# Attention values of blocks 2 and 3 asked for at tiles 9 and 13 in a fused four-layer kernel

## The chip, the cores and the metric

The kernel runs on one core of a Trainium2 chip, as one program. The core has five engines that run side by side and meet only at semaphores: PE (TensorE, the matrix engine), DVE (VectorE), ACT (ScalarE), POOL (GpSimd) and SP (SyncE, which here only waits and issues DMAs). Data come from HBM by DMA. The metric is the device time of one execution in microseconds (us).

## The reference, cut to what matters

There are 2048 tokens (32 sequences of 64) of 256 channels, and four layers in a row: a retention-like cross attention, a mixture of 16 experts (6 chosen), an ordinary cross attention with 16 heads of 16 channels, and a second mixture (4 chosen, and a shared expert). The change lies in the third layer, whose keys and values are both the input `ctx_2048`:

```python
scores = jnp.einsum('bhqd,bhkd->bhqk', qh, kh) / math.sqrt(hd)
scores = jnp.where(causal[None, None], scores, jnp.asarray(MASKED_BIAS, scores.dtype))
attn = jax.nn.softmax(scores, axis=-1)
out = jnp.einsum('bhqk,bhkd->bhqd', attn, vh)
...
x = x + _L0_xattn_ref(_layernorm(x, axis=-1), ctx_2048, ctx_2048, ...)
x = x + _L0_ffn_ref(_layernorm(x, axis=-1), ...)
x = x + _L1_xattn_ref(_layernorm(x, axis=-1), ctx_2048, ctx_2048)
x = x + _L1_ffn_ref(_layernorm(x, axis=-1), ...)
```

## The kernel before

Each engine has its own instruction stream, written out by hand, and nothing reorders it. The third layer treats the tokens in 16 tiles of 128 (numbered 0 to 15), that is, in four blocks of four tiles. On PE a loop runs over i = 0 to 17. Iteration i does, in this order:

- the scores of tile i (line 1735, with a mask product on line 1732 ahead of each half), which wait for the keys of that tile and signal `s_done`, twice for each tile;
- the transposes of the normalised tile i + 1, from which its queries are made (line 1409, `psum<-ident,xn`);
- the products of tile i - 2 with its values, called PV below (line 1764), which wait for the values (`vals_in`) and for the transposed probabilities (`pT_evac`), and signal `pv_done`;
- the transposes of the probabilities of tile i - 1 (line 1778).

From i = 7 on, steps of the next layer's router are put between these (line 1409 with `row_buf`, lines 1427 to 1430, line 1473).

The other engines follow. DVE takes each tile's scores from PSUM (line 1322) and their maxima (line 1327), divides the finished PV by its row sums (lines 1332 and 1334, `orec` and `onorm`), and takes in the results of the layer before for a tile some way ahead (`take_sums`, line 1301). POOL subtracts the maxima (line 692) and adds the attention to x (line 679). ACT does the exponentials (line 904) and copies the transposed probabilities (line 894).

The values come in four pieces of the input `in_vals`, one for each block of four tiles. Those of block 0 go to a buffer of their own (`vals_early`) long before the attention, with the semaphore `vals_in[0]`. Those of blocks 1, 2 and 3 go to three separate parts of one buffer (`vals`, which the trace calls arena), 1088 KB each, and all three count on one semaphore, `vals_in[1]`. Each transfer adds 16 to it. The kernel before lets every PV from tile 4 on wait for 48, that is, for all three.

SP issues the transfers, in the order of its stream. In the loop below, `load_keys(t)` for t from 7 on waits until the scores of tile t - 2 are done (two key buffers are used in turn), `load_sums` asks for two pieces of 128 KB for one tile, and at t = 7 the three slabs of the next layer's shared expert (384 KB each) are asked for once PV of tile 3 is done. A transfer of keys has 1024 KB.

```python
for t in range(5, NT):
    load_keys(t)
    if t == 7:
        sp.wait_ge(pv_done, TPB)
        for m in range(SHARED_SLABS):
            sp.dma_start(w_raw[:, m, :], w1_d[m]).then_inc(slab_in, 16)
    if t - 4 < NBLK:
        load_values(t - 4)
    if t + 6 < NT:
        load_sums(t + 6)
sp.wait_ge(att_added, NT)
```

Here NT is 16 and TPB and NBLK are 4. After the loop SP waits for the last tile's attention to be added, and asks for the experts of the second mixture.

Of the kernel before, what the change touches and what calls it, by code (L numbers as in the profile page):

```python
# [37 lines left out]
NBLK = TOK // BLK  # L38
TPB = BLK // P
# [37 lines left out]
PIECES = 4  # L77
# [6 lines left out]
def retention_mixture_layers(nc, x_d, ctxT_d, keys_d, vals_d, wh_d, wg_d, wo_d, gamma_d, beta_d, router_d,  # L84
# [5 lines left out]
    with ExitStack() as ctx:  # L90
# [3 lines left out]
        def sem(name):  # L94
            return ctx.enter_context(nc.semaphore(name))
# [165 lines left out]
        def stage_of(j, i):  # L261

            return i - TPB * j - ROUTE_FROM
# [27 lines left out]
        def pair_bank(t):  # L291
# [8 lines left out]
        vals_in = [sem(f"vals_in{b}") for b in range(2)]  # L300
# [3 lines left out]
            for n in ("var_ready", "rstd_ready", "xn_ready", "tr_done", "tr_evac"))  # L304
# [18 lines left out]
            pT_evac, pv_done, att_added = (sem(n) for n in (  # L323
                "s_done", "s_evac", "smax_ready", "shifted",
                "probs_ready", "pT_done", "pT_evac", "pv_done", "att_added"))
# [37 lines left out]
        def key_slot(t):  # L363

            return t if t < 4 else 2 * (t % 2)

        def keys_loaded(t):

            return 16 * PIECES if t < 2 else 16 if t < 4 else 16 * (t // 2 + (PIECES - 1) * (1 - t % 2))
# [10 lines left out]
        def at_least(eng, semaphore, value):  # L380

            if not isinstance(value, int) or value > 0:
                eng.wait_ge(semaphore, value)
# [4 lines left out]
        def _(sp):  # L388
# [78 lines left out]
            def load_keys(t):  # L467
                if t > 3:
                    sp.wait_ge(s_done, DK * (2 * t - 7 if t < 6 else t - 1))
                sp.dma_start(keys_at(t), keys_d[t]).then_inc(keys_in[key_slot(t)], 16)  # L470

            def load_values(b):
                n = B // NBLK
                sp.dma_start(vals[:, n * b:n * (b + 1)], vals_d[b]).then_inc(vals_in[1], 16)
# [28 lines left out]
            def load_sums(t):  # L503
                u, row = (t - TPB) % RING, slice(P * (t - TPB), P * (t - TPB + 1))
                at_least(sp, summed, t - TPB - RING // 2 + 1)
                sp.dma_start(x[:, t, :], sums_d[0][row, :]).then_inc(sums_in[u % (RING // 2)], 16)
                for n in range(1, SUMS):
                    sp.dma_start(sums[:, u, n - 1, :], sums_d[n][row, :]).then_inc(sums_in[u % (RING // 2)], 16)
# [10 lines left out]
# [3 lines that stand above are left out]
                    sp.wait_ge(pv_done, TPB)  # L522
                    for m in range(SHARED_SLABS):
                        sp.dma_start(w_raw[:, m, :], w1_d[m]).then_inc(slab_in, 16)
                if t - 4 < NBLK:
                    load_values(t - 4)
                if t + 6 < NT:
                    load_sums(t + 6)
            sp.wait_ge(att_added, NT)
# [873 lines left out]
        def _(pe):  # L1403
            def transposes(ln, t):

                pe.wait_ge(xn_ready[ln], t + 1)
                at_least(pe, tr_evac[ln], t if ln else t - 3)
                for k in range(DK):
                    last = pe.transpose(tr_bank(ln, t)[:, P * k:P * (k + 1)],
                                        xn_of(ln, t)[:, P * k:P * (k + 1)], ident[:])  # L1410
                last.then_inc(tr_done[ln], 1)
# [55 lines left out]
            def places_of(ln, j):  # L1467
                pe.wait_ge(mask_ready, nth(ln, j))
                at_least(pe, idx_ready, nth(ln, j) - 1)
                out = place_at(ln, j)  # L1470

                def add(to, lhsT, what, start=False, stop=False):
                    return pe.matmul(to, lhsT, what, start=start, stop=stop, skip_group_check=True)

                add(out, ones, bases.unsqueeze(1).broadcast_to([P, TPB, E]), start=True)
                for t in range(TPB if ln == 1 else 0, TPB * j):
                    add(out, ones, mask[:, t].unsqueeze(1).broadcast_to([P, TPB, E]))
                for i in range(TPB - 1):
                    add(out[:, i + 1:], ones,
                        mask[:, TPB * j + i].unsqueeze(1).broadcast_to([P, TPB - 1 - i, E]))  # L1480
                add(out, upto, mask[:, TPB * j:TPB * (j + 1)], stop=True).then_inc(place_done, 1)
# [16 lines left out]
            for t in range(NT):  # L1498
                transposes(0, t)
                if t % TPB == TPB - 1:  # L1500

                    j = t // TPB
# [211 lines left out]
            for i in range(NT + 2):  # L1714
                stages = [(j, stage_of(j, i)) for j in range(NBLK - 1)]
                for j, m in stages:
                    if m == 6:
                        pe.wait_ge(att_norm, i - 2)
                        places_of(3, j)
                    if m in (1, 2):  # L1720
                        pe.wait_ge(tr_evac[2], min(i + 1, NT))
                        transposes(3, TPB * j + 2 * (m - 1))
                if i < NT:
                    p = i % 2
                    pe.wait_ge(keys_in[key_slot(i)], keys_loaded(i))
                    keys = keys_at(i).rearrange("p (g b n) -> p g b n", g=DK, b=2)
                    pe.wait_ge(tr_evac[2], i + 1)
                    for g in range(DK):
                        if i >= 2:
                            pe.wait_ge(s_evac, DK * (i - 2) + g + 1)  # L1730
                        out = bank[4 + 2 * p + g]
                        pe.matmul(out, identb[:], cbig[:], start=True, stop=False, skip_group_check=True)
                        for b in range(2):
                            q = slice(S * b, S * (b + 1))
                            last = pe.matmul(out[q], q_t[:, p, g, q],
                                             keys[:, g, b], start=False, stop=True,
                                             skip_group_check=True)
                        last.then_inc(s_done, 1)

                sent = max([0] + [TPB * j + min(2 * m, TPB) - (m < 3) for j, m in stages if m >= 1])  # L1740
                at_least(pe, tr_evac[3], sent)
                if i + 1 < NT:
                    transposes(2, i + 1)
                for j, m in stages:
                    if m in (2, 3):
                        pe.wait_ge(att_norm, i - 2)
                        for t in range(2 * (m - 2), 2 * (m - 2) + 2):
                            logits(3, TPB * j + t)
                if i >= 2:
                    j = i - 2  # L1750
                    p = j % 2
                    pe.wait_ge(vals_in[min(j // TPB, 1)], 16 * PIECES if j < TPB else 16 * (NBLK - 1))
                    pe.wait_ge(pT_evac, j + 1)
                    at_least(pe, att_norm, j)
                    shifts = sum(m >= 4 for _, m in stages)
                    if shifts > 0:
                        pe.wait_ge(z_ready, NBLK + shifts)
                    placed_blocks = sum(m >= 6 for _, m in stages)
                    if placed_blocks > 0:
                        pe.wait_ge(idx_ready, NBLK - 1 + placed_blocks)  # L1760
                    for b in range(2):
                        for n in range(PAIRS):
                            q = slice(P * n + S * b, P * n + S * (b + 1))
                            last = pe.matmul(bank[1][S * b:S * (b + 1), VW * n:VW * (n + 1)], probsT[:, p, q],
                                             (vals_early if j < TPB else vals)[:, 2 * j + b, n, :], start=True, stop=True)
                    last.then_inc(pv_done, 1)
                for j, m in stages:
                    if m in (1, 2):
                        pe.wait_ge(tr_evac[2], min(i + 2, NT))
                        transposes(3, TPB * j + 2 * (m - 1) + 1)  # L1770
                if 1 <= i <= NT:
                    j = i - 1
                    p = j % 2
                    at_least(pe, pT_evac, j)
                    for n in range(PAIRS):
                        if n % 4 == 0:
                            pe.wait_ge(probs_ready, DK * j + n // 4 + 1)
                        last = pe.transpose(bank[2 + n // 4][:, P * (n % 4):P * (n % 4 + 1)],
                                            probs[:, p, P * n:P * (n + 1)], ident[:])
                    last.then_inc(pT_done, 1)  # L1780
# [208 lines left out]
```

## Time and profile before

| what | us |
|---|---|
| median of three runs | 872.19 |
| the three runs | 863.18, 872.19, 878.41 |
| the profiled execution | 863.34 |
| its span, first to last instruction | 861.2 |
| PE busy in the span | 736.9 (86%) |
| DVE busy | 514.3 (60%) |
| ACT busy | 439.6 (51%) |
| POOL busy | 525.3 (61%) |

The rows are those of one execution, the profiled one. The third layer's attention lies between about 440 and 582 us of its span. The time ahead of and behind the span is 863.34 - 861.2 = 2.1 us. A row of the timeline says when a group of equal instructions began, how long it took, what it wrote and read, and in brackets how long the engine had been idle before it and what ended that idleness.

### The profile page before, as it was taken

Reading aid. Unit: us, or ns where it says so; the run is one execution under the profiler, and the core shown is the slowest. Engines: PE = TensorE matmul, PEld = TensorE weight load, DVE = VectorE, ACT = ScalarE, POOL = GpSimd, SP = SyncE. Lnnn points to the kernel's source line nnn. Section 1 sums busy time; section 2 is a strip of 40 time slices with the busy share of each in tenths; the row PEclk is TensorE's granted clock in tenths of the full one; section 3 lists DMA queues with packets and bytes.
Section 4 is the critical chain, followed back from the end, with each engine's and each line's share of the span. In section 5 each row is a group of like instructions: output and inputs, shape, how many; then the busy total and the mean of one; then the engine's idle time right before and its main releaser. Section 6 shows DMA issues by size and latency. Waiting matters only on the chain. (4 is left out here: it accounts for less than half of the span.)

```text
span 861.2 us, 19920 instructions
## 1 busy us (share of the span) xinstructions
PE 736.9 (86%) x5066; PEld 628.3 (73%) x5085; DVE 514.3 (60%) x1403; ACT 439.6 (51%) x1074; POOL 525.3 (61%) x512
## 2 busy tenths in 40 slices
PE   5986779999699999999978687769787999999980
PEld 2665658878598999999935454558676889999980
DVE  5374757799487555455448468735647865555541
ACT  4145356555377666566634355225235866666650
POOL 3087627778446777677655445567771667777753
PEclk9998979999889999999979798958999999999995
DMA  9800027898457888988769642219864768888896
GB/s 304 265 8 25 25 82 278 302 306 305 172 99 108 124 167 127 166 125 139 127 159 370 249 148 98 92 69 356 324 235 138 111 101 124 125 124 125 124 240 152
DMA packets 118952, 144.68 MB, mean 168 GB/s; under 512 B 34976, under 2 KB 102176, under 8 KB 116640
## 3 DMA queue, kind: packets, MB, share of 16 engines
q1 hardware_dynamic: 88416, 101.59, 38.3%
q0 software_dynamic: 30432, 41.83, 27.7%
q8 instruction: 50, 0.82, 0.4%
q14 instruction: 54, 0.44, 0.2%
HBM read 91.07 MB, written 57.31 MB: 172 GB/s over the span
## 5 line engine op out<-in xcount | busy, mean ns | idle before, releaser
L660 POOL DMA_INDIRECT sums<-ys,meta x87 | 134.9, 1550 | 78.0 <-ACT ys L884 42.1
L660 POOL DMA_INDIRECT last<-ys,meta x79 | 124.1, 1571 | 80.6 <-ACT ys L884 56.0
L636 POOL DMA_INDIRECT region<-row_buf,place_idx x136 | 141.1, 1037 | 41.1 <-issue 40.7
L1415 PE MATMUL psum<-experts_hi,xTe_hi 128*128 x332 | 123.4, 372 | 9.2 <-issue 4.5
L1275 DVE TENSOR_TENSOR xTe_lo<-psum,xTe_hi 128x256 fp32r<-128x256 f32 x166 | 70.2, 423 | 99.4 <-ACT xTe_hi L864 99.2
L884 ACT ACTIVATE ys<-psum,meta 128x256 f32<-128x256 f32 x166 | 78.7, 474 | 63.9 <-PE psum L1417 53.3
L1415 PE MATMUL psum<-experts_hi,hTe_hi 88*128 x332 | 107.7, 324 | 1.9 <-DVE hTe_lo L1292 1.8
L1416 PE MATMUL psum<-arena,xTe_hi 128*128 x332 | 107.9, 325 | 0.0
L1417 PE MATMUL psum<-experts_hi,xTe_lo 128*128 x332 | 107.8, 325 | 0.0
L1417 PE MATMUL psum<-experts_hi,hTe_lo 88*128 x332 | 93.6, 282 | 0.0
L1416 PE MATMUL psum<-arena,hTe_hi 88*128 x332 | 93.2, 281 | 0.0
L869 ACT ACTIVATE work<-psum 128x176 f32<-128x176 f32 x166 | 52.8, 318 | 75.0 <-PE psum L1417 71.9
L1286 DVE TENSOR_TENSOR work<-work,psum 128x176 f32<-128x176 f32 x166 | 55.7, 336 | 54.4 <-ACT work L869 54.4
L1415 PEld LDWEIGHTS psum<-experts_hi,xTe_hi 128*128 128x128 f32 x332 | 62.9, 190 | 17.2 <-issue 16.0
L1292 DVE TENSOR_TENSOR hTe_lo<-psum,hTe_hi 88x256 fp32r<-88x256 f32 x166 | 69.7, 420 | 3.9 <-ACT hTe_hi L876 3.8
L1665 PE MATMUL psum<-ident,xg 128*128 128x128 f32 x332 | 64.7, 276 | 7.6 <-DMA meta<-region 7.6
L864 ACT CAST xTe_hi<-psum 128x256 fp32r<-128x256 f32 x166 | 60.6, 365 | 11.4 <-PE psum L1665 9.5
L1415 PEld LDWEIGHTS psum<-experts_hi,hTe_hi 88*128 88x128 f32 x332 | 62.6, 189 | 3.8 <-issue 3.7
L1690 PE MATMUL psum<-ident,work 128*88 128x128 f32 x332 | 63.5, 273 | 0.2 <-DVE work L1286 0.2
L1416 PEld LDWEIGHTS psum<-arena,xTe_hi 128*128 128x128 f32 x332 | 63.4, 191 | 0.1
L1417 PEld LDWEIGHTS psum<-experts_hi,xTe_lo 128*128 128x128 f32 x332 | 63.2, 190 | 0.0
L1416 PEld LDWEIGHTS psum<-arena,hTe_hi 88*128 88x128 f32 x332 | 63.0, 190 | 0.0
(276 smaller groups left out, 1779.4 us busy)
## 6 DMA issues: line engine op xcount, KB each, us to landing
xg<-region SPq DMA_DIRECT2D x166, 128.0 KB
arena<-in_wexp SPq DMA_DIRECT2D x32, 608.0 KB, 5.7
arena<-in_keys SPq DMA_DIRECT2D x13, 1024.0 KB, 5.0
w_raw<-in_w SPq DMA_DIRECT2D x25, 384.0 KB, 4.5
region<-xn SPq DMA_DIRECT2D x32, 144.0 KB
arena<-in_vals SPq DMA_DIRECT2D x3, 1088.0 KB, 9.3
meta<-region SPq DMA_DIRECT2D x166, 1.0 KB
last<-in_pad SPq DMA_DIRECT2D x1, 2176.0 KB, 16.9
```

Source lines behind the costliest of these rows:

```text
L636: pool.indirect_dma_start(region_d[layer], bass.IndirectOffsetOnAxis(ap=place_idx[:, t, k:k + 1], axis=0), row_buf[:, t, :], None).then_in ...
L660: pool.indirect_dma_start(by_parity[layer], bass.IndirectOffsetOnAxis(ap=meta[:, i % META, 0:1].bitcast(U32), axis=0), ys[:, i % YS, :], N ...
L864: act.copy(xTe_hi[:, (i + 1) % 2], bank[(i + 1) % 2][:, 0:D]).then_inc(xt_hi, 1)
L884: act.activation(ys[:, j % YS], bank[6 + j % 2][:, 0:D], ACT.Copy, scale=meta[:, j % META, 1:2]).then_inc(ey_evac, 1)
L1275: dve.tensor_tensor(xTe_lo[:, (i + 1) % 2], bank[(i + 1) % 2][:, 0:D], xTe_hi[:, (i + 1) % 2].bitcast(F32), ALU.subtract).then_inc(xt_evac, 1)
L1286: dve.tensor_tensor(he[:, i % 2], sge[:, i % 2], bank[2 + i % 2][:, HID:2 * HID], ALU.mult).then_inc(eh_ready, 1)
L1292: dve.tensor_tensor(hTe_lo[0:HALF_HID, j % 2], bank[4 + j % 2][0:HALF_HID, 0:D], hTe_hi[0:HALF_HID, j % 2].bitcast(F32), ALU.subtract).the ...
L1415: pe.matmul(out, a[0], b[0], start=start, stop=False)
L1416: pe.matmul(out, a[0], b[1], start=False, stop=False)
L1417: return pe.matmul(out, a[1], b[0], start=False, stop=stop)
L1665: last = pe.transpose(bank[t % 2][:, P * k:P * (k + 1)], xg[:, t % XG, P * k:P * (k + 1)], ident[:])
L1690: last = pe.transpose(bank[4 + j % 2][0:HALF_HID, P * k:P * (k + 1)], he[:, j % 2, HALF_HID * k:HALF_HID * (k + 1)], ident[:])
```

## The change

`load_values(b)` is now called at t = 5, 9 and 13 for b = 1, 2 and 3, and no more at t = 5, 6 and 7. For b = 2 and b = 3 SP waits first until PV of tiles 4 and 8 is done. PV of tile j now waits for 16, 32 or 48 on `vals_in[1]`, for blocks 1, 2 and 3.

```diff
@@ SP
-                if t - 4 < NBLK:
-                    load_values(t - 4)
+                if t % TPB == 1:
+                    b = t // TPB
+                    if b > 1:
+                        sp.wait_ge(pv_done, TPB * (b - 1) + 1)
+                    load_values(b)
                 if t + 6 < NT:
                     load_sums(t + 6)
@@ PE
-                    pe.wait_ge(vals_in[min(j // TPB, 1)], 16 * PIECES if j < TPB else 16 * (NBLK - 1))
+                    pe.wait_ge(vals_in[min(j // TPB, 1)], 16 * PIECES if j < TPB else 16 * (j // TPB))
```

SP's stream at tiles 6, 7 and 8, before; L470 are the keys, L474 the values, L506 and L508 the two pieces of a tile's sums, L524 the slabs:

```order
L470 DMA arena<-in_keys 128x2048 [waits s_done]
L474 DMA arena<-in_vals 128x2176
L506 DMA x<-sums 128x256 [waits summed]
L508 DMA arena<-sums 128x256
L470 DMA arena<-in_keys 128x2048 [waits s_done]
L524 DMA w_raw<-in_w 128x768 [waits pv_done]
L524 DMA w_raw<-in_w 128x768 x2
L474 DMA arena<-in_vals 128x2176
L506 DMA x<-sums 128x256 [waits summed]
L508 DMA arena<-sums 128x256
L470 DMA arena<-in_keys 128x2048 [waits s_done]
```

The same place after:

```order
L470 DMA arena<-in_keys 128x2048 [waits s_done]
L506 DMA x<-sums 128x256 [waits summed]
L508 DMA arena<-sums 128x256
L470 DMA arena<-in_keys 128x2048 [waits s_done]
L524 DMA w_raw<-in_w 128x768 [waits pv_done]
L524 DMA w_raw<-in_w 128x768 x2
L506 DMA x<-sums 128x256 [waits summed]
L508 DMA arena<-sums 128x256
L470 DMA arena<-in_keys 128x2048 [waits s_done]
```

The two transfers of values are gone from between the keys of tile 6 and those of tile 8. SP's stream from tile 9 to the end of the loop, before:

```order
L470 DMA arena<-in_keys 128x2048 [waits s_done]
L506 DMA x<-sums 128x256 [waits summed]
L508 DMA arena<-sums 128x256
L470 DMA arena<-in_keys 128x2048 [waits s_done] x6
L418 DMA arena<-in_wexp 128x1216 [waits att_added]
```

And after:

```order
L470 DMA arena<-in_keys 128x2048 [waits s_done]
L474 DMA arena<-in_vals 128x2176 [waits pv_done]
L506 DMA x<-sums 128x256 [waits summed]
L508 DMA arena<-sums 128x256
L470 DMA arena<-in_keys 128x2048 [waits s_done] x4
L474 DMA arena<-in_vals 128x2176 [waits pv_done]
L470 DMA arena<-in_keys 128x2048 [waits s_done] x2
L418 DMA arena<-in_wexp 128x1216 [waits att_added]
```

The values of block 2 now stand behind the keys of tile 9 and ahead of the last sums, those of block 3 between the keys of tiles 13 and 14. The streams of PE, DVE, ACT and POOL hold the same instructions in the same order; on PE only the count waited for on `vals_in[1]` differs.

## Rows read from the trace of the kernel before

**Rows 1.** The page: busiest engine, and the clock granted in 40 slices of the span

```profile
PE 736.9 (86%) x5066; PEld 628.3 (73%) x5085; DVE 514.3 (60%) x1403; ACT 439.6 (51%) x1074; POOL 525.3 (61%) x512
PEclk9998979999889999999979798958999999999995
```

**Rows 2.** Waits of PE in 440 to 600 us: total, times, longest us

```profile
PE psum L1409 <- issue: 8.1, 1, 8.1
PE psum L1764 <- DMA arena<-in_vals: 7.0, 1, 7.0
```

**Rows 3.** Timeline of PE, iterations 5 to 7: start us, us, what

```profile
469.59 1.85 PE L1764 MATMUL psum<-vals_early,work 128*64 128x34 f32 x32
471.37 1.09 PE L1778 MATMUL psum<-ident,work 128*128 128x128 f32 x8
472.61 1.08 PE L1735 MATMUL psum<-arena,q_t 128*64 128x512 f32 x4
...
474.95 0.44 PE L1409 MATMUL psum<-ident,xn 128*128 128x128 f32 x2
482.38 3.23 PE L1764 MATMUL psum<-arena,work 128*64 128x34 f32 x32 [6.99 <-DMA arena<-in_vals]
485.54 1.97 PE L1778 MATMUL psum<-ident,work 128*128 128x128 f32 x8
487.69 1.08 PE L1735 MATMUL psum<-arena,q_t 128*64 128x512 f32 x4 [0.18 <-issue]
```

**Rows 4.** Timeline of SP, 430 to 620 us: its DMA issues

```profile
455.15 0.46 SPq L474 DMA_DIRECT2D arena<-in_vals  x1
...
469.33 0.33 SPq L470 DMA_DIRECT2D arena<-in_keys  x1
471.47 1.53 SPq L524 DMA_DIRECT2D w_raw<-in_w  x3
473.05 0.71 SPq L474 DMA_DIRECT2D arena<-in_vals  x1
...
475.06 0.45 SPq L470 DMA_DIRECT2D arena<-in_keys  x1
...
490.14 0.33 SPq L470 DMA_DIRECT2D arena<-in_keys  x1
```

**Rows 5.** Line 474, all three transfers of values: time from issue to landing

```profile
DMA to landing us min/median/max: 8.7/9.3/9.7
```

**Rows 6.** Line 474 from 470 us on, the values of block 3 alone

```profile
DMA to landing us min/median/max: 9.3/9.3/9.3
```

**Rows 7.** Line 470, the 14 transfers of keys in 425 to 600 us

```profile
DMA to landing us min/median/max: 4.7/5.3/10.4
```

**Rows 8.** Windows of 6 us: engines' busy time, granted clock, DMA share, GB/s

```profile
466.00:472.00 6.00, 5.85 (x56) 3.62 (x56) 5.18 (x14) 2.92 (x5) 4.04 (x4) 1.00 1.02 399
476.00:482.00 6.00, 0.00 (x0) 0.00 (x0) 0.59 (x1) 0.77 (x2) 1.87 (x2) 0.60 1.04 422
482.00:488.00 6.00, 5.44 (x42) 4.99 (x45) 2.22 (x7) 0.45 (x1) 1.39 (x4) 0.55 0.36 137
```

**Rows 9.** Timeline of DVE: the division after PV of tiles 3 and 4

```profile
471.48 0.26 DVE L1332 RECIPROCAL orec<-psum 128x16 f32<-128x16 f32 x1 [0.58 <-PE psum L1764]
...
475.90 0.69 DVE L1327 TENSOR_REDUCE smax<-work 128x8 f32<-128x512 f32 x1
485.65 0.26 DVE L1332 RECIPROCAL orec<-psum 128x16 f32<-128x16 f32 x1 [9.05 <-PE psum L1764]
```

**Rows 10.** Timeline of PE: scores of tiles 8 and 11, PV of tiles 8 and 12

```profile
493.63 1.08 PE L1735 MATMUL psum<-arena,q_t 128*64 128x512 f32 x4
...
513.52 1.85 PE L1764 MATMUL psum<-arena,work 128*64 128x34 f32 x32
...
517.86 1.08 PE L1735 MATMUL psum<-arena,q_t 128*64 128x512 f32 x4
...
547.54 1.85 PE L1764 MATMUL psum<-arena,work 128*64 128x34 f32 x32
```

**Rows 11.** Timeline of POOL: the attention of the last tile is added

```profile
581.18 0.72 POOL L679 TENSOR_TENSOR x<-x,onorm 128x256 f32<-128x256 f32 x1 [4.62 <-DVE onorm L1334]
```

## The prediction

> **What bounds the kernel now.** I read the page first: PE is busy for 86% of the span, far ahead of the others, and its clock is below full in several slices [rows 1]. So time is won where PE idles. The waits of PE in the stretch of the third layer's attention come next. The second longest is the one that the change names: PE stands 7.0 us, once, in front of a PV (line 1764), for the values [rows 2]. The longest (8.1 us) comes 80 us later and has to do with the router's tiles; the change doesn't touch it. The timeline shows where the wait lies [rows 3]. In iteration 5 PE goes from PV of tile 3 straight on to the scores of tile 6 at 472.61. It is through with the query transposes at 474.95 + 0.44 = 475.4, and PV of tile 4 begins only at 482.38. What it waits for is not its own block's transfer. The values of block 1 were issued at 455.15 [rows 4], and the slowest of the three transfers took 9.7 us [rows 5], so they were there by 464.9, over 10 us early. The last of the three was issued at 473.05 [rows 4], because it stands behind the slabs that wait for PV of tile 3, and took 9.3 us [rows 6]: 473.05 + 9.3 = 482.35, just ahead of 482.38. Block 1's product waits for block 3's values.
>
> Is the wait on the path? In 476 to 482 us PE does nothing at all, DVE works 0.59 us, ACT 0.77 and POOL 1.87 [rows 8]. Nobody catches up on anything, so when PE goes on, all of them go on 7 us late. DVE's own wait at that place is 9.05 us, against 0.58 a tile before [rows 9].
>
> **Part 1, the wait removed.** What is late next for PV of tile 4, once the values count by block? Its other conditions (the transposed probabilities of tile 4, the division of tile 3, which DVE began at 471.48 [rows 9]) come from work of iteration 5, and were all met when the same step ran in iteration 5 without a wait. So PV begins at 475.4: minus 7.0 us.
>
> The stall has a tail. The granted clock is 1.00 in 466 to 472 us, and 0.60 and 0.55 in the two windows of the stall and behind it, which is PE falling to the lower of its two levels (1.2 of 2.4 GHz) after it had stood idle [rows 8]. At that level PV takes 3.23 us instead of 1.85 and the transposes of probabilities 1.97 instead of 1.09 [rows 3]: 1.38 + 0.88 = 2.26 us. The scores of tile 7 then run at full speed again (1.08 us). Sum: 6.99 + 2.26 = 9.25 us. A second way to count gives the same: from the scores of tile 6 to those of tile 7 it is 487.69 - 472.61 = 15.08 us. The tiles before them have a pitch that I take from the same step plus work: 474.95 + 0.44 - 472.61 = 2.78 us to the end of the transposes, then 1.85 + 1.09 us, some 5.7 us in all. The difference is 9.4 us. I take **9.3 us**, and the scores of tile 7 at 487.69 - 9.3 = 478.4.
>
> **Part 2, what SP issues until tile 8.** The values of blocks 2 and 3 no longer stand ahead of the keys of tiles 7 and 8 and the sums of tiles 12 and 13. This can only bring those earlier. The keys of tile 7 were issued at 469.33 [rows 4]; a median transfer of keys takes 5.3 us and the slowest 10.4 [rows 7], so they land at 474.6, needed at 478.4. The keys of tile 8 go out at 475.06 minus the 0.4 us or so that SP saves. They are needed at 493.63 - 9.3 = 484.3 [rows 10]. At the median they land at 480; even with the 10.4 us of the fullest queue they land at 485.1, which would give a new wait of 0.8 us. I take 0, since 1088 KB at the 422 GB/s of that window [rows 8], 2.6 us, have left the queue in front of them, and keep 0.8 for the range.
>
> **Part 3, what is added.** At t = 9 SP has two waits now: the keys of tile 9 wait for the scores of tile 7, as before (they went out at 490.14 [rows 4], now at 480.8), and the values of block 2 wait for PV of tile 4, which by part 1 ends at 475.4 + 1.85 = 477.2. That is met 3.6 us earlier, so the new wait costs nothing and holds up nothing queued behind it (the sums of tile 15, the keys of tile 10). The same at t = 13: the keys wait for the scores of tile 11, which end at 517.86 + 1.08 - 9.3 = 509.6, and PV of tile 8 ends at 513.52 + 1.85 - 9.3 = 506.1 [rows 10]. Do the values come in time? Block 2: issued at 481.2, landed at 490.9 at the slowest rate of rows 5, needed by PV of tile 8 at 513.52 - 9.3 = 504.2: 13 us to spare. Block 3: issued at 510.0, landed at 519.7, needed at 547.54 - 9.3 = 538.2: 18 us to spare. The moved transfers push back the keys behind them by no more than 2.6 us, and those have a whole tile's time. Their queue is free there: the DMA share in 482 to 488 us is 0.36, where it is 1.04 in the stall [rows 8]. Cost: 0.
>
> Here the Trainium skill gives another price for a transfer. Its page DMA: Bandwidth & Descriptors, section "Anatomy of one DMA — SWDGE (gpsimd) path", has a fit of about 2.0 us plus the bytes at 436 GB/s. By it, as an estimate, 1088 KB would take 4.6 us, block 3's values would be there at 477.6, and the stall to be removed would be 2.2 us and not 7.0. The trace doesn't agree: 9.3 us here, behind a queue that is full (share 1.04), and PE's own wait of 6.99 us ends when they land.
>
> **Part 4, what lies behind.** The 9.3 us must get through to the end. Everything that PE waits for later in this layer hangs on PV through DVE and POOL, whose streams are unchanged, and moves along with it. The experts of the second mixture are asked for when POOL has added the last tile (581.18 [rows 11]), so those 16 transfers start 9.3 us earlier as well. No load that PE waits for was asked for ahead of the stall at a fixed time. So the whole gain is carried on, except where DVE had profited from the pause: it enters tile 7 rested, and without the stall it enters as it did tile 6, with 0.58 us to spare per tile [rows 9]. Its extra work for the router comes in iterations 8 and 9. I bound that loss by 0 and 2 us.
>
> **Sum.** 861.2 + 2.1 = 863.3 us for the profiled execution, minus 9.3 = **854.0 us**. The median of the three runs (872.19) is 8.9 us above that execution. The four executions that I have (863.18, 863.34, 872.19, 878.41) have a mean of 869.3, and nothing tells where the next one falls. I set the prediction against that mean: 869.3 - 9.3 = **860 us**. The gain is 1.1%; two per cent, about what a measurement of this kernel can tell from no change, would be 17 us.
>
> **The rivals.**
>
> *A part comes back.* DVE, or the keys of tile 8, stops PE again in tiles 7 to 9. For it: DVE is busy 5.18 of 6 us in 466 to 472 us [rows 8], the least spare of all engines but PE. A wait of PE also costs clock, as 2.26 us for 6.99 shows. Against it: the scores of tile 6 followed the work of iteration 5 without a wait [rows 3], with the same work on DVE. Price: 0.8 us for the keys, up to 2 for DVE, and a dip of up to 2.3 us; the gain would be 4 to 6 us, own execution 857 to 859, against the mean 863 to 865.
>
> *One stall is traded for two* (the side of slower). Values of blocks 2 and 3 are now asked for late, and PV of tiles 8 and 12 each could wait as PV of tile 4 did. The point from which it decides: block 2's values would have to land after 504.2, 23 us after their issue, and to eat the gain after 513.5, 32 us; block 3's after 28 us. The slowest of this kind took 9.7. Price, if both stalls were as long as the old one: -9.3 + 18.6 = 9.3 us more, 872.6 for the own execution, 879 against the mean.
>
> *The change doesn't do what it says.* PV of tile 4 could be held up by something else that ended at about the same time, hidden behind the last semaphore. For it: a wait for several semaphores shows only the last. Against it: the busy times of DVE, ACT and POOL in the window, and DVE's wait on PE and not the other way round. Price: no change, 863 for the own execution and 869 against the mean.
>
> *It gives more.* The queue is full from 466 to 482 us; without the two transfers keys and sums come earlier. But PE waited for none of them there, so more than 1 us beyond the sum needs a wait that the rows don't show. Own execution 850 to 852.
>
> **How the numbers follow.** The forecast (gain 7 to 10 us) has 0.76, a part coming back 0.12, more 0.04, no effect 0.04, two stalls 0.04. The range must also take in the spread of the executions: the lowest (863.18) minus 9.3 and 2 more gives 852; the highest (878.41) minus 9.3 gives 869, and the mean without any gain is 869 too, so I set 870 as the upper end and 851 as the lower. The chance of more than 2% faster is small by the mechanism, but the shown spread is itself 1.8%, and a median of low executions (854) would stand 2.1% under 872.19: 0.11. Slower by over 2% needs the two stalls and an unlucky draw: 0.02. Within 2%: 0.87.
>
> **What would show it.** In the profile after, PV of tile 4 begins within 0.5 us of the end of the query transposes, takes 1.85 us, and the granted clock stays at 1.00 there; the scores of tile 7 follow those of tile 6 by 5.7 to 6 us; PE has no wait for `in_vals`; block 2's values are issued right after the keys of tile 9; the last addition of POOL comes near 572 us and the span is near 852. I am wrong if PE waits for keys or for DVE in iterations 6 to 9 for more than 2 us in all, or if the end of the attention moves by less than 7 us.

## The result, and the profile after

The changed kernel has a median of 859.77 us over four runs (854.87 to 866.37), the kernel before 871.74 over four (863.18 to 878.41). All ratios here are taken from the fast runs alone (some executions are over 1.5% slower than the fastest of the same kernel), so they aren't the quotients of the medians beside them. The ratio is 0.988, with a 95% interval of 0.9835 to 0.993: 6 to 14 us less, clear of noise and within 2%. A second comparison on another occasion (the first of the experiments below) gave 856.43 against 869.64 us, ratio 0.986 (0.981 to 0.990). The 9.3 us forecast are a ratio of 0.989, within both intervals.

The page of the profile after answers to [rows 1]. PE has the same share of the span as before (86%), though 10.0 us more of busy time, and the clock is below 9 tenths in 10 of the 40 slices, as before.

```profile
PE 746.9 (86%) x5085; PEld 633.2 (73%) x5085; DVE 514.0 (59%) x1403; ACT 439.5 (51%) x1074; POOL 525.4 (61%) x512
...
PEclk9998979999899999999979996759898999999995
```

The waits of PE in 440 to 600 us, answering to [rows 2] (total, times, longest), have no `in_vals` any more; the longest stands as it was.

```profile
PE psum L1412 <- issue: 8.1, 1, 8.1
PE psum L1412 <- DVE x_lo L1002: 5.1, 3, 2.2
```

Next come the rows that answer to [rows 3], in the timeline of PE through iterations 5 to 7 (line numbers are 3 higher now). The columns are start, duration, what, and the idle time before it.

```profile
471.41 1.85 PE L1767 MATMUL psum<-vals_early,work 128*64 128x34 f32 x32
473.19 1.09 PE L1781 MATMUL psum<-ident,work 128*128 128x128 f32 x8
...
474.42 1.08 PE L1738 MATMUL psum<-arena,q_t 128*64 128x512 f32 x4
...
476.76 0.44 PE L1412 MATMUL psum<-ident,xn 128*128 128x128 f32 x2
477.13 1.85 PE L1767 MATMUL psum<-arena,work 128*64 128x34 f32 x32
478.91 1.09 PE L1781 MATMUL psum<-ident,work 128*128 128x128 f32 x8
...
480.15 1.08 PE L1738 MATMUL psum<-arena,q_t 128*64 128x512 f32 x4
```

PV of tile 4 now begins as the query transposes end, at full speed, and the scores of tile 7 follow those of tile 6 by 5.73 us, not 15.08. The windows that answer to [rows 8] (length, busy us of PE, its weight loads, DVE, ACT and POOL, the granted clock, DMA share, GB/s) have no hole and no fallen clock:

```profile
471.00:477.00 6.00, 6.00 (x56) 3.55 (x54) 5.24 (x13) 2.57 (x5) 3.86 (x6) 1.00 0.80 285
477.00:483.00 6.00, 6.00 (x57) 3.49 (x55) 5.17 (x13) 3.44 (x7) 5.15 (x10) 1.00 0.92 352
483.00:489.00 6.00, 6.00 (x57) 3.62 (x57) 5.17 (x13) 4.23 (x9) 2.77 (x4) 1.00 0.86 304
```

SP's issues, answering to [rows 4], show the new places: block 2's values right behind the keys of tile 9, block 3's behind those of tile 13, and the first expert load, which comes when the attention is finished.

```profile
455.21 0.45 SPq L474 DMA_DIRECT2D arena<-in_vals  x1
...
482.60 0.33 SPq L470 DMA_DIRECT2D arena<-in_keys  x1
482.98 1.13 SPq L474 DMA_DIRECT2D arena<-in_vals  x1
...
510.27 0.78 SPq L474 DMA_DIRECT2D arena<-in_vals  x1
...
574.37 13.93 SPq L418 DMA_DIRECT2D arena<-in_wexp  x16
```

POOL adds the last tile at 573.61, which answers to 581.18 in [rows 11]:

```profile
573.61 0.73 POOL L682 TENSOR_TENSOR x<-x,onorm 128x256 f32<-128x256 f32 x1 [4.62 <-DVE onorm L1337]
```

One thing in this profile runs against the result. Its span is 864.2 us, 3 us *more* than before, though the attention ended over 7 us earlier. So in this one execution some 10 us more than before went by behind the attention. Whether the change does that was the first question for the experiments.

### The profile page after: what moved, and what is told of

It reads as the page before. It is cut to its first block and busy times, and to the rows that moved or that the text cites. A ratio compares the mean times of both kernels' runs of the same rounds, so it can differ in the third digit from the quotient of the medians.

```text
span 864.2 us, 19939 instructions
## 1 busy us (share of the span) xinstructions
PE 746.9 (86%) x5085; PEld 633.2 (73%) x5085; DVE 514.0 (59%) x1403; ACT 439.5 (51%) x1074; POOL 525.4 (61%) x512
## 5 line engine op out<-in xcount | busy, mean ns | idle before, releaser
L1668 PE MATMUL psum<-ident,xg 128*128 128x128 f32 x332 | 64.8, 277 | 6.8 <-DMA meta<-region 6.8
```

What stands on the lines that cost most here:

```text
L1668: last = pe.transpose(bank[t % 2][:, P * k:P * (k + 1)], xg[:, t % XG, P * k:P * (k + 1)], ident[:])
```

## The experiments

Each kernel was run beside the kernel before; the ratios are to that.

**The change once more.** No edit.

> The changed kernel once more, for a second profile and a closer ratio. Theory (the stall in front of the first product of block 1 goes, with its tail at the lower clock, 9.3 us): ratio 0.989 (0.984 to 0.993); in the trace the products of tile 4 start within 0.5 us of the end of the query transposes of tile 7 and take 1.85 us. From the scores of tile 4 to the first expert load it should take about 9.3 us less than before (before: 461.16 to 581.93, 120.8 us). The first profile of the changed kernel had a span of 864.2 us, 3 us more than before, although the attention ended 7.6 us earlier; rival A (the change costs time in the second mixture in every execution): the stretch from the first expert load to the end of the span is again 9 us or more longer than before's 279.3 us. Rival B (chance of the clock and of the scatters, not tied to the change): it lies anywhere from 274 to 290.

Ratio 0.986 (0.981 to 0.990). This profile has a span of 852.4 us. PV of tile 4 starts at 476.86, 0.07 us ahead of the modelled end of the transposes, and takes 1.85 us. The last addition on POOL and the first expert load:

```profile
571.80 0.73 POOL L682 TENSOR_TENSOR x<-x,onorm 128x256 f32<-128x256 f32 x1 [4.65 <-DVE onorm L1337]
```

```profile
572.56 13.91 SPq L418 DMA_DIRECT2D arena<-in_wexp  x16
```

To compare executions I cut each span at four places read from the timelines: the start of the scores of tile 4, of the first expert load, and of the first and the last result tile of the second mixture that ACT writes (`ys`). Times between them in us, one execution of each kernel (the last two are described at the end of the experiments):

| profile | scores of tile 4 to first expert load | first expert load to first ys | first ys to last ys | first expert load to end |
|---|---|---|---|---|
| before | 120.8 | 83.6 | 178.3 | 279.3 |
| changed, first | 111.4 | 88.3 | 183.9 | 289.8 |
| changed, again | 109.9 | 83.9 | 178.5 | 279.8 |
| own counts | 111.4 | 83.9 | 178.7 | 279.9 |
| block 3 first | 112.2 | 83.6 | 185.6 | 287.5 |
| stall filled | 117.4 | 84.4 | 178.1 | 280.0 |
| block 2 at tile 11 | 110.3 | 86.6 | 182.3 | 286.3 |
| block 2 at tile 12 | 121.0 | 85.3 | 177.9 | 280.5 |
| keys of tile 3 ahead | 112.4 | 85.4 | 179.6 | 283.5 |
| and sends later | 104.3 | 95.3 | 180.5 | 293.5 |

The first column is where the change is, and it moves by 9.4 and 10.9 us in the two profiles of it. The 1.5 us between these two lie behind the stall that was removed: from the scores of tile 7 to the first expert load the profiles have 94.2 us before, 94.2 in the first and 92.7 in the second, and the waits of PE there are nearly the same. What differs is the clock behind them: after the same wait of 2.16 us for DVE, for example, the PV that follows takes 3.23 us in the first (518.58) and 2.29 in the second (518.05). In the last column all kernels but the last one, which has a cause of its own, lie between 279 and 290, and this doesn't follow what was changed: the same kernel shows 289.8 and 279.8. So rival A falls: the loss isn't in every execution, and by the medians the kernel gained no less than its attention did. Two places show what was different in the first of the two. 30 us behind the first expert load the granted clock was 0.76 in the first, where the second profile has 0.94, for about the same work. Over the whole stretch up to the first `ys` PE was busy 74.8 us in the first (574 to 663 us, clock 0.88) and 70.1 in the second (572.5 to 656.5, clock 0.95), 4.8 us apart, and the stretch itself differs by 4.4. The windows of 20 us, of the first and of the second profile:

```profile
604.00:624.00 20.00, 16.79 (x107) 14.52 (x106) 10.54 (x42) 3.49 (x8) 15.13 (x16) 0.76 0.64 246
```

```profile
602.00:622.00 20.00, 15.88 (x112) 13.31 (x111) 11.45 (x45) 4.48 (x9) 15.32 (x16) 0.94 0.64 245
```

And ACT waited longer for the scatters of its results to land, before it could use their buffers again. The waits in 655 to 850 us (total, times, longest), first profile and second:

```profile
ACT ys L887 <- DMA last<-ys,meta: 11.2, 10, 4.2
```

```profile
ACT ys L887 <- DMA last<-ys,meta: 3.7, 2, 2.5
```

The profiles of "block 3 first" and "block 2 at tile 11", the others with a long last stretch (287.5 and 286.3 us), have 13.9 and 8.4 us of that wait. These profiles can't show where all of the spread between runs comes from, but over 10 us of it lies in this last stretch. Why a scatter takes longer in one execution than in another, and why the clock was lower, was not settled.

**Only the counts.** Loads at tiles 5, 6 and 7 as before, but each block has a count of its own. (Two semaphores of the first layer, long done with, serve for blocks 2 and 3.)

```diff
-                sp.dma_start(vals[:, n * b:n * (b + 1)], vals_d[b]).then_inc(vals_in[1], 16)
+                sp.dma_start(vals[:, n * b:n * (b + 1)], vals_d[b]).then_inc((vals_in[1], ctx_in[0], ctx_in[1])[b - 1], 16)
...
-                    pe.wait_ge(vals_in[min(j // TPB, 1)], 16 * PIECES if j < TPB else 16 * (NBLK - 1))
+                    pe.wait_ge(*((vals_in[0], 16 * PIECES), (vals_in[1], 16), (ctx_in[0], 32), (ctx_in[1], 32))[j // TPB])
```

> Only the waits: the values of blocks 2 and 3 are asked for at tiles 6 and 7 as before, but each block counts on a semaphore of its own, and each product waits for its own block alone. Theory (the gain lies in what the product waits for, and the place of the transfers costs nothing): no wait in front of the products of tile 4, ratio 0.989 as with the change. Rival (the relief of the full queue matters too): the keys of tile 7 land at 476.7 and of tile 8 at up to 485, a wait of 0.5 to 2 us with a dip of the clock comes up in tiles 7 or 8, ratio 0.991 to 0.995.

Ratio 0.987 (0.982 to 0.992). PV of tile 4 follows the query transposes without a wait:

```profile
478.17 0.44 PE L1409 MATMUL psum<-ident,xn 128*128 128x128 f32 x2
478.54 1.85 PE L1764 MATMUL psum<-arena,work 128*64 128x34 f32 x32
```

So the wait is what the gain comes from, and moving the loads isn't needed for it. The rival has a small part right. The keys of tile 8 took 10.4 us before, too, hidden behind the stall. Now that PE doesn't stand still, they, issued at 478.28 behind the slabs and block 3's values, take 9.9 us to land, and the scores of tile 8 (line 1732, then 1735) wait for them:

```profile
486.97 0.38 PE L1409 MATMUL psum<-ident,row_buf 128*128 128x128 f32 x2
488.27 0.39 PE L1732 MATMUL psum<-cbig,identb 128*128 128x512 bf16 x1 [0.91 <-DMA arena<-in_keys]
488.58 1.08 PE L1735 MATMUL psum<-arena,q_t 128*64 128x512 f32 x4
```

0.9 us: the later loads buy that much, too little for the ratios to tell.

**Only the place of block 3's load.** The count waited for stays 48.

```diff
-                if t - 4 < NBLK:
-                    load_values(t - 4)
+                if t == 5:
+                    load_values(1)
+                if t == 6:
+                    load_values(2)
+                    load_values(3)
```

> Only the place of one transfer: the values of block 3 are asked for at tile 6 right behind those of block 2, ahead of the shared slabs, and the count waited for stays 48 as before. From tile 6's keys on 3456 KB stand in the queue, at 400 GB/s 8.8 us. Theory (the product waits for nothing but the landing of block 3's values): they land at about 475, the wait of 7.0 us falls to 0 to 1 us, the clock stays up, ratio 0.988 to 0.991; the keys of tile 7, now behind 1088 KB more, may cost 0 to 1 us. Rival (something else holds up the product, and the last semaphore hides it): the products of tile 4 still start 4 us or more after the query transposes, ratio 0.995 to 1.002.

Ratio 0.989 (0.986 to 0.993). The two loads took up to 10.7 us to land, so block 3's was there at about 478.8, and PV of tile 4 began at 479.01, as the transposes ended, with some 0.2 us to spare.

```profile
478.64 0.44 PE L1412 MATMUL psum<-ident,xn 128*128 128x128 f32 x2
479.01 1.85 PE L1767 MATMUL psum<-arena,work 128*64 128x34 f32 x32
```

With block 3's transfer asked for one tile earlier and the same count, PE doesn't wait for values at all. The keys of tile 7, now behind them, cost 0.28 us. The rival (a hidden other condition) falls: only the place of block 3's transfer was changed, and the wait is gone.

**The stall filled with work.** The kernel before, with products that nobody reads (`FILL` is 100):

```diff
-                    pe.wait_ge(vals_in[min(j // TPB, 1)], 16 * PIECES if j < TPB else 16 * (NBLK - 1))
                     pe.wait_ge(pT_evac, j + 1)
                     at_least(pe, att_norm, j)
+                    if j == TPB:
+                        for _ in range(FILL):
+                            pe.matmul(bank[1][:, 400:512], zeros[:], cbig[:, 0:112], start=True, stop=True)
+                    pe.wait_ge(vals_in[min(j // TPB, 1)], 16 * PIECES if j < TPB else 16 * (NBLK - 1))
```

> The kernel before with 100 extra products (128x112, zeros, into 112 unused columns of a bank, read by nobody) in front of the wait for the values in iteration 6, which fill 5 to 6.5 of the 7.0 us in which TensorE stands. Theory (the tail of 2.26 us is the clock that fell in the stall): the products of tile 4 start at the same time as before (7.0 us after the query transposes), but take 1.85 us and not 3.23, the transposes behind them 1.09 and not 1.97, the granted clock stays near 1.00; 2.3 us less than before, ratio 0.997. Rival (they are slow for another reason, such as the full DMA queue or cold buffers): 3.23 and 1.97 us again, ratio 1.000.

```profile
472.44 0.44 PE L1410 MATMUL psum<-ident,xn 128*128 128x128 f32 x2
472.72 5.08 PE L1757 MATMUL psum<-cbig,zeros 128*128 128x112 bf16 x100
478.78 1.85 PE L1768 MATMUL psum<-arena,work 128*64 128x34 f32 x32 [0.98 <-DMA arena<-in_vals]
480.55 1.09 PE L1782 MATMUL psum<-ident,work 128*128 128x128 f32 x8
```

The clock stays up and the tail is gone: 1.85 and 1.09 us, and not 3.23 and 1.97. PV still waits for the same transfer. Ratio 0.998 (0.995 to 1.000), as forecast, though that interval just includes no change and the trace carries the verdict. The first column of the table is 3.4 us shorter; 2.26 of it is the tail and 1.1 the values, which landed a little earlier in this execution (478.78 - 472.88 = 5.9 us behind the transposes, against 7.0).

**How late is too late.** The change, with block 2's values at tile 11, and at tile 12, instead of 9.

```diff
-                if t % TPB == 1:
-                    b = t // TPB
+                if t in (5, 11, 13):
+                    b = {5: 1, 11: 2, 13: 3}[t]
```

> The change, with the values of block 2 asked for at tile 11 and not 9 (block 3's at 13). The keys of tile 11 go out when the scores of tile 9 are done (about 496.3 in the last profile of the change), the values right behind them at 496.8; the products of tile 8 were at 504.2. Theory (a product waits exactly for its own block's landing, 13 us or so are to spare at tile 9): with 8.7 to 9.7 us to the landing they are there at 505.5 to 506.5, a wait of 1.3 to 2.3 us in front of the products of tile 8 and perhaps a short dip of the clock; with an emptier queue (6 to 7.5 us) none. Ratio to before 0.986 to 0.991. Rival (asking late costs nothing in any case, since scores and products swap): no wait at all however late.

Ratio 0.990 (0.987 to 0.993). The values went out at 501.47 and took 7.2 us: they were there at 508.7. PV of tile 8 began at 508.90, with no wait in front. So it came out at the early end of what was expected, with 0.2 us to spare.

```profile
508.90 1.85 PE L1767 MATMUL psum<-arena,work 128*64 128x34 f32 x32
```

> The same with block 2's values at tile 12. The keys of tile 12 go out at the end of the scores of tile 10, about 503.1, the values at 503.5, the products of tile 8 are due at 504.2. Theory: they wait for 8.7 to 9.7 us minus 0.7, that is 7 to 9 us, and the clock falls as in the old stall, 2.3 us more: the whole gain is gone, ratio 0.996 to 1.002. Rival as for tile 11: no wait, ratio 0.986.

Ratio 1.001 (0.997 to 1.005): the whole gain is gone, and the first column of the table is 121.0 us again. The old stall stands in front of PV of tile 8, with its tail:

```profile
505.75 1.08 PE L1738 MATMUL psum<-arena,q_t 128*64 128x512 f32 x4
...
514.27 3.23 PE L1767 MATMUL psum<-arena,work 128*64 128x34 f32 x32 [6.28 <-DMA arena<-in_vals]
517.43 1.97 PE L1781 MATMUL psum<-ident,work 128*128 128x128 f32 x8
```

The values were issued at 507.24 and landed 7.0 us later; 6.3 us of wait, not 7 to 9, because they landed sooner than the 8.7 to 9.7 us of [rows 5]; the DMA share was 0.80 in 507 to 514 us, against 1.04 in the old stall. The rival (late costs nothing) falls. Tile 11 was the last place without a wait, with nothing left in hand; tile 9 has some 13 us.

**Two attempts at more.** The changed kernel, with the keys of tile 3 asked for two tiles' sums earlier, because PE waited 1.6 us for them in the profile before and 2.2 and 0.9 in the two of the change (the text below has 0 for the second, which is wrong):

```diff
-            for t in range(TPB, 2 * TPB):
+            for t in (4, 5):
                 load_sums(t)
             load_keys(3)
+            for t in (6, 7):
+                load_sums(t)
```

> The change, and in the queue of the sums of tiles 4 to 7 (eight transfers) the keys of tile 3 are asked for behind the sums of tile 5, no longer behind those of tile 7. TensorE waited 1.6 us for them in the profile before, 2.2 in the first of the change (with the scores at half speed behind it), 0 in the second. Theory (what stands ahead in the queue sets the landing): the keys are asked for 1.9 us earlier and the wait is gone in every execution, 0 to 3.5 us less than the change; ratio to before 0.982 to 0.987. Rival (the sums of tiles 6 and 7, now behind 1024 KB, are late for VectorE, whose stream holds the scores behind them): a wait of VectorE of 2 us or more comes in at iteration 2 and the gain is gone or turned round.

Ratio 0.991 (0.9875 to 0.994), no better than the change. In this profile the wait for the keys is gone, but not in every execution, as the theory had it: the next kernel holds the same edit, and its profile has 1.1 us of it. Another wait came in its place. DVE waits 0.31 us for the sums of tile 6, and the norm of tiles 4 to 7 hangs on those of tiles 6 and 7; POOL's scale is late for ACT, ACT's normalised tile for PE, which stands 2.55 us and comes back at the lower clock (0.4 us of this wait were there before, 0 and 0.8 in the two profiles of the change, where the keys held PE up just ahead of it, and 2.6 in the next kernel). How much of it the later sums cause was only argued: DVE's own wait is far below the 2 us of the rival.

```profile
455.70 0.78 DVE L1306 TENSOR_TENSOR x<-x,arena 128x256 f32<-128x256 f32 x1 [0.31 <-DMA arena<-sums]
```

```profile
460.11 1.09 ACT L746 ACTIVATE xn<-x,offset,rstd 128x256 f32<-128x256 f32 x2 [2.35 <-POOL offset L594]
```

```profile
460.76 0.44 PE L1414 MATMUL psum<-ident,xn 128*128 128x128 f32 x2 [2.55 <-ACT xn L746]
461.13 2.89 PE L1769 MATMUL psum<-vals_early,work 128*64 128x34 f32 x32
```

And on top of that, the longest wait of the layer, 8.1 us, taken out:

```diff
-                if t >= NT - 2:
-                    send_rows(3, 0, 2 * (t - NT + 2), 2 * (t - NT + 2) + 2)
+                if t == NT - 1:
+                    send_rows(3, 0, 0, 2)
             for t in range(NT - 2, NT):
                 add_attention(t)
             norm_scale(3, NBLK - 1)
             split_slab(2)
+            send_rows(3, 0, 2, TPB)
```

> e7 with another stall taken out: the rows of block 0 that GpSimd sends between the attention additions of tiles 12 and 13 (8 indirect transfers, 10 us of GpSimd) are sent no longer there, 8 go behind the addition of tile 13, and 8 behind that of tile 15. TensorE's longest wait of the layer, 8.1 us in iteration 16, hangs on them. Theory (a stall is worth something only where nothing later holds the same amount): the 8.1 us in the attention go, but GpSimd has the same 64 sends to do, which end where the first tiles of the second mixture begin; the last send moves by 0 to 3 us at most, and the gain beside e7 is 0 to 3 us; ratio 0.979 to 0.987. Rival (TensorE's wait is all on the path, as that of the values was): 9 us less than e7, ratio 0.972 to 0.977.

Ratio 0.996 (0.992 to 0.999): slower than the change, whose second interval ends at 0.990, and by the medians 4.1 us slower than the kernel that it builds on (867.25 against 863.17 us; the intervals of the two ratios overlap a little). The attention did get 8 us shorter (104.3 us in the first column, 112.4 without this edit), and more than that came back: POOL's last send, an indirect transfer of 1 us, starts at 648.61 us. That is 77.0 us after the first expert load, where it was 64.8 without this edit (643.54 - 578.70), so 12.2 us later by that measure, and 4.1 us later counted from the scores of tile 4. PE now waits for the rows it brings, 8.7 us in 575 to 680 us, where the second profile of the change has 0.7. The row of this kernel, then that of the change:

```profile
PE psum L1671 <- DMA meta<-region: 8.7, 2, 8.0
```

```profile
PE psum L1668 <- DMA meta<-region: 0.7, 1, 0.7
```

I had counted the sends but not their place: eight more of them now stand behind the end of the attention, 8 times the 1.27 us from one send to the next, 10 us, and only those ahead of it are hidden. The other 2 us are two sends near the end that took 1.62 and 2.18 us and not 0.96. No version ran that beats the change.

## Why the prediction was right

**The wait and its cause (part 1)** held to the letter. The product waited for block 3's landing; own counts, an earlier load of block 3 and the change each take the wait away by another edit, and one that makes block 2 land late puts one of the same kind back.

**The tail of 2.26 us** is the clock that falls while PE stands: filled with idle work the stall leaves no tail, and the late load at tile 12 brings it back with the same 3.23 and 1.97 us.

**The queue until tile 8 (part 2).** The keys of tile 8 were not late after the change. They weren't asked for 0.4 us earlier, though: they go out when the scores of tile 6 are done (issued at 476.88, scores ended at 476.83), and so it was before (475.06 and 475.02). The 0.8 us kept for the range showed where the relief is missing: 0.9 us with own counts, 0.3 for the keys of tile 7 with block 3 first.

**The added waits and the moved loads (part 3)** cost nothing. Block 2's values, issued at 482.98 in the first profile, took 8.7 us and were there at 491.7; PV of tile 8 began at 504.43, so 12.7 us were to spare (13 forecast). The new wait on PV of tile 4 (ended at 478.98) was met 3.6 us before SP came to it at 482.60. One step of this part was wrong without a price: the queue isn't free where the values now go. The share of 0.36 was that of a stretch in which PE came back from the stall; in 483 to 489 us of the first profile it is 0.86. Blocks 2 and 3, moved there, took 8.7 and 7.3 us in the first profile, 7.7 and 7.1 in the second. The fit of the Trainium skill (DMA: Bandwidth & Descriptors, section "Anatomy of one DMA — SWDGE (gpsimd) path"), by which 1088 KB would take 4.6 us as an estimate, is given there for transfers issued by GpSimd, and these are issued by SP. It stays below every such transfer measured here, of which the shortest took 7.0 us.

**The carry to the end (part 4)** held on the whole: 9.4 us less in the attention in the first profile, 10.9 in the second, and 12 and 13 us by the medians, whose intervals hold 9.3. DVE took nothing back. The 1.5 us by which the second profile exceeds the first are the clock behind later waits, as shown above; what the medians have beyond that can't be told from the spread of the executions. My two signs for the end came out unevenly: the last addition at 573.6 and 571.8 (near 572 forecast), the span 864.2 and 852.4 (near 852 forecast). Such absolute times also hold what executions differ by ahead of the attention: the scores of tile 4 came 1.8 and 1.5 us later than in the profile before. Had only the first profile been at hand, its span would have spoken against a gain that the medians show.

**The rivals.** "A part comes back" was seen only in the two kernels that keep block 3's values ahead of the keys of tile 7 or 8, at 0.3 and 0.9 us. "It gives more" came out in the second profile by its number (10.9 us less in the attention), but not by its mechanism: keys and sums that come earlier play no part in the 1.5 us, the clock does. "One stall is traded for two" was right as a mechanism, and its point of decision lies between tiles 11 and 12; the change stays well on this side of it. "Doesn't do what it says" is refuted by the kernel with only block 3's place changed.

**The choice of 860 us**, against the mean of four executions and not the profiled one (854), was what the median bore out (859.8). That it did so to 0.2 us is luck: the kernel before had a median of 871.7 and not 869.3, and the medians lie 12.0 us apart and not 9.3, and these two differences cancel.

## What to carry to other kernels

When several transfers count on one semaphore and the consumer waits for the total, its wait ends with the last of them, however early its own data came; compare the landing of each (issue plus time to landing) with the end of the wait. A wait is worth its length, plus the tail at the lower clock, when all engines idle in it and nothing later has the same slack; PE's longest wait in this layer was removed here at a loss, because the edit that did it put POOL's sends where they set the next start. Whether another way to remove it would pay was not tried. And one profile with a longer span is no verdict: cut it at milestones and look which stretch moved, then take a second one.

## What the runs showed of the hardware

After 7.0 us without work TensorE came back at the lower of its levels and took 5.20 us (3.23 + 1.97) over its next two groups, where 2.94 (1.85 + 1.09) is usual; after 6.3 us it was the same. A hundred products of 112 columns in its place, 5.08 us of them, kept the granted clock at 1.00, though the engine still stood for the last 0.98 us.

After shorter waits the clock differed from one execution to the next: behind 1.73 us without work in iteration 9, the first half of the scores took 1.98 us in the profile before (502.17) and 1.08 in both of the change.

The time from issue to landing of a transfer of values (1088 KB) was 7.0 us at the shortest (block 2 at tile 12) and 10.9 at the longest (block 1 in the profile of the filled stall), and 8.5 and 10.7 where two were issued together. Of keys (1024 KB) it was 4.7 to 5.0 us in the profile before from tile 9 on, and 10.4 for tile 8, issued 2 us behind the slabs and values, with sums between.
